# Edge rows scattered into three tables by one indirect store, a shorter first row group, weights on GpSimd's queue and 25 equal node chunks in a one-core graph kernel

## The chip, the cores and the metric

The kernel runs on one core of a Trainium2 chip. A core has five engines that run their own instruction streams and wait for each other by semaphores: TensorE (PE, matrix products), VectorE (DVE), ScalarE (ACT), GpSimd (POOL) and SyncE (SP, which only issues transfers here). Transfers between DRAM and the core's memory run on 16 DMA engines. The metric is the device time of one execution in microseconds.

## What is computed

A layer of a graph network with 12,500 nodes of 128 features and 400,000 edges sorted by target:

```python
centers = jnp.linspace(0.0, CUTOFF, NUM_RBF)                      # 50 centres, CUTOFF = 10
rbf = jnp.exp(-(distances[:, None] - centers) ** 2 / (2.0 * width * width))
cut = 0.5 * (jnp.cos(jnp.pi * distances / CUTOFF) + 1.0) * (distances <= CUTOFF).astype(h.dtype)
W = (jax.nn.silu(rbf @ fw1 + fb1) @ fw2 + fb2) * cut[:, None]
messages = (h[src] @ pw + pb) * W
agg = jax.ops.segment_sum(messages, dst, num_segments=num_atoms)
return h + (jax.nn.silu(agg @ mw1 + mb1) @ mw2 + mb2)
...
x = _layernorm(x + ref(x, edge_index, edge_weight, ...), axis=-1)
```

An edge longer than the cutoff adds nothing. The distances are spread evenly from 0 to 56.25, so that about 18 of 100 edges count ("near" edges).

## The kernel before

**Stages.** First the node table `proj_rows` = x @ pw + pb is computed in 25 slices of 512 nodes (the last has 212) and stored to DRAM: SP loads a slice into the ring `x_ring` (8 places, L400), TensorE turns it (L753) and multiplies it (L761), ScalarE copies twice (L634, L652) and puts the bias (L639), SP stores it (L433). When all are stored SP raises `proj_table`. Then a loop runs over 564 tiles of 128 near edges, four tiles making a macro (141 macros). At the end come the last node chunks.

**One macro of the loop.** GpSimd gathers the 128 projected rows of each tile by an indirect DMA (`gather_tile`, L575), into one of four slots; macro m waits until the message of macro m - 4 has been read. TensorE makes `ps_h` from the radial functions (L789), ScalarE applies the silu (`act_t`, L679), TensorE makes the filter `ps_w` (L795, L798), VectorE multiplies it with the gathered rows (`message`, L1177), TensorE sums the messages into windows of 64 targets by a product with `member` (L807, member made by VectorE at L1171), and VectorE adds the four windows to `agg` (L1193).

**Radial functions.** For a unit of 16 tiles SP loads the distances from `tile_dist` in DRAM, spread over 64 partitions in each half (`dist_bc`, L406), and ScalarE makes the square (L671) and the exponential (L674) two macros ahead of the unit; exponential and silu each need a load of ScalarE's function table.

**Near edges.** The 400,000 edges lie as 640 rows of 625, in five groups of 128 rows. For a group VectorE marks the far edges (L974 to L985) and closes the gaps in each row by shifts of 1, 2, 4, ... 512 columns (`shift_by`: three masked copies a step, L996 and twice L998), pairs distance and packed node numbers (`pair_up`, L1003, L1004), and the 128 rows of 640 pairs go to `pair_rows` in DRAM. Then every tile of the group must find its 128 edges: TensorE sums the counts, the ends of the rows go to `row_ends`, an indirect lookup reads four ends for each tile (`quad`, L561), VectorE works out addresses, and three indirect gathers (`piece`, L569) bring what the tile takes from up to three rows; VectorE selects (L1061 to L1068), stores the distances to `tile_dist`, and makes the tables of sources, targets and cutoff values that the loop reads. The first group is prepared ahead of the loop (`prepare_first`), the others in it, a step per macro, in an order set by the constants `N_...` and counted from `start_of(k)`.

**Nodes.** When all edges of a chunk of 512 nodes are summed (the macro numbers `NODE_AFTER`), the node network runs on it (L820, L686, L826, L829), then residual, statistics and normalisation (L1201 to L1232, L695). Chunks 22, 23 and 24 close after the loop; the last has 212 nodes.

Order on each engine is written out by hand; nothing reorders it. GpSimd's instructions, for example, run in the order of this loop:

```python
for m in range(MACROS):
    prepare(m)
    ...
    if m >= SLOT_MACROS:
        pool.wait_ge(main.msg_ready, m - SLOT_MACROS + 1)
    for t in range(MACRO):
        gather_tile(src_tab[k % 2], c + t, MACRO * (m % SLOT_MACROS) + t, main.gathered[m % SLOT_MACROS])
```

Of the kernel before, what the change touches and what calls it, by code (L numbers as in the profile page):

```python
# [12 lines left out]
P = 128  # L13
# [3 lines left out]
EDGE_COLS = 625  # L17
ROWS = EDGES // EDGE_COLS
ROW_GROUPS = ROWS // P
ROW_SLOTS = -(-EDGE_COLS // P) * P  # L20
STEPS = EDGE_COLS.bit_length()
# [3 lines left out]
FAR = 2 * CUTOFF  # L25
NO_NODE = 65536.0
NO_ROW = 1.0e6
# [14 lines left out]
UNITS = -(-TILES // UNIT)  # L42
SLOT_MACROS = 4
# [3 lines left out]
def group_of(m):  # L47
# [13 lines left out]
CHUNK_NODES = P * CHUNK  # L61
CHUNKS = -(-NODES // CHUNK_NODES)

NODE_AFTER = (30, 42, 51, 58, 65, 71, 76, 81, 86, 91, 95, 99, 103, 107, 111, 114, 118, 121, 125, 128, 131, 134,
              137, 139, 141)


ENDING = CHUNKS - 3  # L70
# [19 lines left out]

N_DROP, N_SHIFT0, N_PAIR = 0, 3, 3 + STEPS
N_SPREAD, N_ENDS, N_FIND, N_ADDRESS = 3, 5, 6, 9
N_SELECT, N_ANGLE, N_COSINE, N_ROWS, N_TABLES = 18, 19, 20, 21, 23
# [7 lines left out]
def chunk_nodes(i):  # L101

    n = min(CHUNK_NODES, NODES - i % CHUNKS * CHUNK_NODES)
    return n, n // CHUNK


def is_last(i):

    return i % CHUNKS == CHUNKS - 1


def parts_of(i):


    n = chunk_nodes(i)[1]
    return [(0, n)] if n % 16 == 0 else [(0, n // 16 * 16), (n // 16 * 16, n)]


def transfers(i):

    return sum(len(parts_of(j)) for j in range(i % RING, i + 1, RING))
# [11 lines left out]
def build(nc, x, src, dst, edge_weight, fw1, fb1, fw2, fb2, pw, pb, mw1, mb1, mw2, mb2, out):  # L133
    ctx = ExitStack()
    with ctx:
# [7 lines left out]
        pair_rows = nc.dram_tensor("pair_rows", (ROWS * ROW_SLOTS, 2), I32).ap()  # L143
        row_ends = nc.dram_tensor("row_ends", (ROWS + 8, 1), F32).ap()
        tile_dist = nc.dram_tensor("tile_dist", (UNITS * UNIT, P), F32).ap()

        pairs_of_row = pair_rows.rearrange("(r s) c -> r (s c)", s=ROW_SLOTS)
        ends_flat = row_ends.rearrange("r a -> a r")
        edge_tiles = [a.rearrange("(t s) -> t s", s=P) for a in (edge_weight, src, dst)]
        edge_rows = [a.rearrange("(r c) -> r c", c=EDGE_COLS) for a in (edge_weight, src, dst)]  # L150

        def rows_of(table, i):
            first, n = i % CHUNKS * CHUNK_NODES, chunk_nodes(i)[0]
            return table[first:first + n, :].rearrange("(p j) f -> p (j f)", j=CHUNK)
# [7 lines left out]
        upto = sb("upto", [P, P])  # L162
# [9 lines left out]
        next_row_i = sb("next_row_i", [P, 3], I32)  # L172
        next_row = sb("next_row", [P, 3])
        no_ends = sb("no_ends", [1, ROWS + 8])
# [15 lines left out]

        near_dist = sb("near_dist", [P, 2, ROW_SLOTS])
        near_ids = sb("near_ids", [P, ROW_SLOTS], I32)
        src_in = sb("src_in", [P, EDGE_COLS], I32)
        dst_in = sb("dst_in", [P, EDGE_COLS], I32)
        pairs = sb("pairs", [P, ROW_SLOTS, 2], I32)
        pairs_f = pairs.bitcast(F32)
        drop = sb("drop", [P, EDGE_COLS])
        dropped = sb("dropped", [P, EDGE_COLS])
        move = sb("move", [P, EDGE_COLS], I16)
        moves_now = sb("moves_now", [P, EDGE_COLS], I16)  # L200
        ones_cols = sb("ones_cols", [P, EDGE_COLS])
        counts = sb("counts", [P, ROW_GROUPS])
        before = sb("before", [P, ROW_GROUPS + 1])
        spread = sb("spread", [P, P])
        ends = sb("ends", [P, ROWS])
        ended = sb("ended", [P, ROWS])
        row_at = sb("row_at", [P, 1])
        row_at_i = sb("row_at_i", [P, 1], I32)
        quad = sb("quad", [P, 4])
        splits = sb("splits", [P, 4])  # L210
        row_start = sb("row_start", [P, 1])
        address = sb("address", [P, 3])
        address_i = sb("address_i", [P, 3], I32)
        left = sb("left", [P, 1])
        held = sb("held", [P, 1])
        worse = sb("worse", [P, 1])
        bad = sb("bad", [P, 1])
# [1174 lines left out]
```

## Time and profile before

| | us |
|---|---|
| median of 3 runs (lowest to highest) | 1002.75 (1001.04 to 1005.72) |
| the profiled execution | 1008.3 |
| its span in the trace | 1006.6 |
| TensorE busy in the span | 634.4 (63 %) |
| VectorE busy | 577.7 (57 %) |
| GpSimd busy | 574.4 (57 %) |
| ScalarE busy | 356.4 (35 %) |

The span is the time from the first to the last instruction in the trace of one execution; the execution's own time is a little longer. Busy times count instructions that compute or, on GpSimd, that issue an indirect DMA, and shares are means over stages that have different limits. A wait is put down to the event that came last by the profile ("remote" is an event whose sender the view does not name); the ends of matmuls are modelled.

### The profile page before, as it was taken

The numbers are of one execution on the slowest core, as the hardware profiler recorded it, in microseconds if no ns is written. First come the engines' busy times: TensorE is split into PE (matmuls) and PEld (weight loads), VectorE is DVE, ScalarE is ACT, GpSimd is POOL, SyncE is SP. The second block draws the span as 40 slices with busy tenths as digits, with TensorE's granted clock in tenths as the row PEclk, the third lists the DMA queues.
The fourth block names the chain that finished last, engine by engine and source line by source line (L and its number), as shares of the span: only waits on it lengthen the run. The fifth ranks groups of instructions, "written<-read, shape, count | busy, mean of one in ns | idle before, by whom it ended". The sixth has DMA issues, their size and how long they took to land.

```text
span 1006.6 us, 12094 instructions
## 1 busy us (share of the span) xinstructions
PE 634.4 (63%) x3572; PEld 542.0 (54%) x3572; DVE 577.7 (57%) x2138; ACT 356.4 (35%) x486; POOL 574.4 (57%) x639
## 2 busy tenths in 40 slices
PE   6845664746757476675737757575747667656384
PEld 5734554645646455564635646464636566546373
DVE  5765843657954554795547449762835346433347
ACT  5983122222223223322431433152324433523253
POOL 4056665666666566666556566566646566565440
PEclk9967777787777797697878879596977779777788
DMA  7961632321315322131443313151422433251111
GB/s 257 329 150 44 165 116 64 84 65 43 82 45 139 83 71 63 42 80 44 133 118 95 82 45 80 39 156 50 106 56 66 129 79 69 71 139 45 32 58 69
DMA packets 56911, 92.65 MB, mean 92 GB/s; under 512 B 12996, under 2 KB 32260, under 8 KB 56840
## 3 DMA queue, kind: packets, MB, share of 16 engines
q1 hardware_dynamic: 37576, 52.14, 17.6%
q0 software_dynamic: 19168, 39.68, 16.5%
q8 instruction: 30, 0.49, 0.2%
q14 instruction: 41, 0.34, 0.1%
q10 hardware_dynamic: 96, 0.00, 0.0%
HBM read 75.40 MB, written 16.37 MB: 91 GB/s over the span
## 4 chain that ended last, share of the span: by engine, by line
DVE 30%; another core or an unknown queue 25%; PE 22%; issue 12%; ACT 7%; DVEq 2%; DMA 2%; POOL 0%; SPq 0%; POOLq 0%
PE ps_w L798 6%; PE ps_sum L807 6%; DVE agg L1193 5%; PE ps_h L789 5%; DVE message L1177 4%; DVE near_dist L998 3%; DVE near_ids L998 3%; DVE member L1171 2%; PE ps_w L795 2%; DVE move L996 2%; ACT act_t L679 1%; PE ps_node L829 1%; ACT L679 1%; ACT L674 1%
## 5 line engine op out<-in xcount | busy, mean ns | idle before, releaser
L575 POOL DMA_INDIRECT gathered<-proj_rows,src_tab x564 | 545.0, 966 | 332.0 <-DVE message L1177 170.0
L1177 DVE TENSOR_TENSOR message<-ps_w,gathered 128x512 f32<-128x512 f32 x141 | 97.5, 692 | 258.2 <-remote 134.4
L807 PE MATMUL ps_sum<-member,message 128*128 128x64 f32 x1128 | 179.8, 312 | 93.3 <-DVE message L1177 61.6
L807 PEld LDWEIGHTS ps_sum<-member,message 128*128 128x128 f32 x1128 | 172.1, 232 | 102.9 <-DVE message L1177 68.3
L679 ACT ACTIVATE act_t<-ps_h 128x512 f32<-128x512 f32 x141 | 81.5, 595 | 405.3 <-remote 233.8
L795 PE MATMUL ps_w<-bias_rhs,one_lanes 128*128 128x512 bf16 x141 | 65.1, 462 | 219.6 <-ACT act_t L679 171.4
L798 PEld LDWEIGHTS ps_w<-fw_sb,act_t 128*128 128x128 f32 x1128 | 187.5, 236 | 19.9 <-issue 4.9
L1193 DVE TENSOR_TENSOR agg<-agg,ps_sum 128x64 f32 x564 | 122.5, 217 | 119.5 <-remote 83.2
L789 PE MATMUL ps_h<-rbf,fw_halves 128*128 128x256 f32 x564 | 177.3, 440 | 18.0 <-issue 18.0
L798 PE MATMUL ps_w<-fw_sb,act_t 128*128 128x128 f32 x1128 | 185.9, 319 | 0.1
L1171 DVE TENSOR_SCALAR member<-iota_f,dst_tab,cut_tab 128x64 f32<-128x64 f32 x564 | 179.3, 328 | 0.9 <-issue 0.8
L795 PEld LDWEIGHTS ps_w<-bias_rhs,one_lanes 128*128 128x128 bf16 x141 | 14.8, 105 | 249.8 <-ACT act_t L679 189.9
L789 PEld LDWEIGHTS ps_h<-rbf,fw_halves 128*128 128x128 f32 x564 | 114.5, 221 | 42.3 <-issue 31.3
L686 ACT ACTIVATE node_act<-ps_node,mb_col 128x512 f32<-128x512 f32 (+1 forms) x24 | 16.2, 677 | 218.2 <-remote 106.1
L679 ACT ACT_TABLE_LOAD x36 | 46.2, 1283 | 0.6
L674 ACT ACT_TABLE_LOAD x35 | 44.9, 1283 | 0.6
L671 ACT ACTIVATE square<-dist_bc,rbf_shift,rbf_scale 128x1024 f32<-128x1024 f32 x36 | 44.4, 1233 | 0.0
L695 ACT ACTIVATE x_ring<-x_ring,shift,rstd 128x128 f32<-128x128 f32 x96 | 39.1, 484 | 4.6 <-DVEq L1225 4.6
L674 ACT ACTIVATE rbf<-square 128x1024 f32<-128x1024 f32 x36 | 38.0, 1057 | 0.4
L998 DVE COPY_PREDICATED near_dist<-moves_now,near_dist 128x624 f32<-128x624 int16 (+9 forms) x50 | 37.3, 747 | 0.2
L998 DVE COPY_PREDICATED near_ids<-moves_now,near_ids 128x624 int32<-128x624 int16 (+9 forms) x50 | 37.2, 744 | 0.0
L996 DVE COPY_PREDICATED move<-moves_now,move 128x624 int16<-128x624 int16 (+8 forms) x45 | 34.4, 764 | 1.5
(154 smaller groups left out, 486.3 us busy)
## 6 DMA issues: line engine op xcount, KB each, us to landing
dist_bc<-tile_dist SPq DMA_DIRECT2D x70, 256.0 KB
x_ring<-in_x SPq DMA_DIRECT2D x48, 256.0 KB, 5.0
gathered<-proj_rows,src_tab POOLq DMA_INDIRECT x564
proj_rows<-x_ring SPq DMA_DIRECT2D x24, 256.0 KB, 4.3
out_nodes<-x_ring SPq DMA_DIRECT2D x24, 256.0 KB
pair_rows<-pairs SPq DMA_DIRECT2D x4, 640.0 KB
near_dist<-in_edge_weight SPq DMA_DIRECT2D x5, 312.5 KB
src_in<-in_src SPq DMA_DIRECT2D x5, 312.5 KB
```

The lines of the kernel that those rows point to most:

```text
L575: nc.gpsimd.indirect_dma_start(out=gathered[:, slot, :], out_offset=None, in_=proj, in_offset=bass.IndirectOffsetOnAxis(ap=table[:, c:c + ...
L674: nc.scalar.activation(rbf[:, parity, :, :], square[:, :], ACT.Exp, scale=-1.0 / (2.0 * WIDTH * WIDTH)).then_inc(p.rbf_ready, 1)
L679: nc.scalar.activation(act_t[:, parity, :], ps_h[parity][:, :], ACT.Silu).then_inc(p.act_ready, 1)
L789: last = nc.tensor.matmul(ps_h[n % 2][:, 256 * half:256 * half + 256], fw1_halves[:, half, :], rbf[:, parity, n % MACRO, :], start=True, s ...
L795: nc.tensor.matmul(ps_w[n % 2][:, :], one_lanes[:, 0:P], bias_rhs[:, FB2, :, :], start=True, stop=False, skip_group_check=True)
L798: last = nc.tensor.matmul(ps_w[n % 2][:, t * P:(t + 1) * P], act_t[:, n % 2, t * P:(t + 1) * P], fw2_sb[:, :], start=False, stop=True, ski ...
L807: last = nc.tensor.matmul(ps_sum[m % 2][:, WINDOW * t:WINDOW * (t + 1)], message[:, m % 2, t * P:(t + 1) * P], member[:, m % 2, t, :], sta ...
L996: step(V.copy_predicated(move[:, 0:keep], moves_now[:, s:EDGE_COLS], move[:, s:EDGE_COLS]))
L998: step(V.copy_predicated(kept[:, 0:keep], moves_now[:, s:EDGE_COLS], kept[:, s:EDGE_COLS]))
L1171: V.tensor_scalar(member[:, m % 2, t, :], iota_f[:, 0:WINDOW], dst_tab[k % 2][:, c:c + 1], cut_tab[k % 2][:, c:c + 1], ALU.is_equal, ALU.mult)
L1177: V.tensor_tensor(message[:, n % 2, :], ps_w[n % 2][:, :], gathered[:, MACRO * slot:MACRO * (slot + 1), :].rearrange("p t f -> p (t f)"), ...
L1193: V.tensor_tensor(agg[:, bass.ds(start, WINDOW)], agg[:, bass.ds(start, WINDOW)], ps_sum[m % 2][:, WINDOW * t:WINDOW * (t + 1)], ALU.add). ...
```

## The change

- The edge rows are no longer all 625 long. Group 0 has rows of 509, groups 1 to 3 of 660, group 4 of 636, and of each row only 144 (group 0) or 192 places are kept and stored. Group 0 takes 9 shift steps for 10.
- The near edges of each row are written straight to where they belong: one indirect store per group, by GpSimd, puts row r at its place in one of three tables (r mod 3) that have a place for every tile edge. The tables are emptied beforehand; a row's tail may run over the empty places behind it, and the next rows stand in the other tables. A tile is then read with three plain loads and merged by OR (node numbers) and minimum (distances). The store of `pair_rows`, `row_ends`, the quad lookup, the three piece gathers and the selection go.
- SP loads x first and the first edges behind; the eight weight loads move to GpSimd's queue; the second group's edges are loaded after the projection loop, ahead of the signal `proj_table`; group 0's distances are stored by SP.
- The distances are spread over 51 partitions in each half for 64; ScalarE clears `dist_bc` once at the start.
- Node chunks have 500 nodes (125 rows of four), 25 of them equal, with transfers of 125 rows in one piece. Only the last two close behind the last message, for three.
- The last unit has one macro, and its radial functions are now made for that alone, at macro 136 for 138. The groups start at tiles 0, 88, 200, 316 and 436.

The core of the diff:

```diff
-EDGE_COLS = 625
+ROW_COLS = (509, 660, 660, 660, 636)
+KEPT = (144, 192, 192, 192, 192)
+THIRDS = 3
-GROUP_STARTS = (0, 96, 208, 320, 436, TILES)
+GROUP_STARTS = (0, 88, 200, 316, 436, TILES)
-N_SPREAD, N_ENDS, N_FIND, N_ADDRESS = 3, 5, 6, 9
-N_SELECT, N_ANGLE, N_COSINE, N_ROWS, N_TABLES = 18, 19, 20, 21, 23
+N_COUNT, N_ADDRESS, N_CHECK, N_LOAD = 3, 5, 7, 15
+N_SELECT, N_ANGLE, N_COSINE, N_ROWS, N_TABLES = 17, 18, 19, 20, 22
...
+            def load_pieces(k):
+                sp.wait_ge(rows_stored, 16 * (k + 1))
+                for c in range(THIRDS):
+                    sp.dma_start(pieces[c][:, :, :].rearrange("p s c -> p (s c)"),
+                                 table_part(c, GROUP_STARTS[k], P)).then_inc(pieces_loaded, 16)
...
-                    sp.dma_start(dist_bc[64 * half:64 * half + 64, parity, 0:macros, :],
-                                 v.rearrange("m t s -> m (t s)").partition_broadcast(64)).then_inc(loaded[parity], 16)
+                    sp.dma_start(dist_bc[64 * half:64 * half + RBF + 1, parity, 0:macros, :],
+                                 v.rearrange("m t s -> m (t s)").partition_broadcast(RBF + 1))\
+                      .then_inc(loaded[parity], 16)
...
+            def scatter_rows(g):
+                pool.wait_ge(addressed, g + 1)
+                pool.wait_ge(compacted, g + 1)
                 nc.gpsimd.indirect_dma_start(
-                    out=quad[:, :], out_offset=None, in_=row_ends,
-                    in_offset=bass.IndirectOffsetOnAxis(ap=row_at_i[:, 0:1], axis=0)).then_inc(quad_loaded, 16)
...
+                    out=slot_tables, out_offset=bass.IndirectOffsetOnAxis(ap=address_i[:, 0:1], axis=0),
+                    in_=pairs[:, 0:KEPT[g], :].rearrange("p s c -> p (s c)"), in_offset=None).then_inc(rows_stored, 16)
...
-                if m % MACRO == 2 and unit < UNITS:
-                    radial(main, unit, unit % 2, 32 * (unit // 2 + 1))
+                if unit < UNITS and m % MACRO == (2 if unit + 1 < UNITS else 0):
+                    radial(main, unit, unit % 2, 32 * (unit // 2 + 1), min(MACRO, MACROS - MACRO * unit))
...
-                keep = EDGE_COLS - s
+                keep = min(cols - s, KEPT[g]) if s >= 256 else cols - s
...
+                done(V.scalar_tensor_tensor(out=row_ids[:, :], in0=pieces[0][:, :, 1], scalar=0, in1=pieces[1][:, :, 1],
+                                            op0=ALU.logical_shift_left, op1=ALU.bitwise_or))
...
+                done(V.tensor_tensor(row_dist[:, :], pieces_f[0][:, :, 0], pieces_f[1][:, :, 0], ALU.min))
```

How it moves instructions, at three places. On GpSimd, from the first group's preparation to the gathers of the fourth group, before (each row is a line of the kernel, what it does, the shape, and how often it stands in a row; `gathered` are the tiles' gathers):

```order
L561 DMA quad<-row_ends,row_at_i 128x4
L584 DMA pair_rows<-pairs 128x1280
L569 DMA piece<-pair_rows,address_i 128x256 x3
L588 DMA tile_dist<-row_dist 96x128
L575 DMA gathered<-proj_rows,src_tab 128x128 x28
L561 DMA quad<-row_ends,row_at_i 128x4
L575 DMA gathered<-proj_rows,src_tab 128x128 x32
L569 DMA piece<-pair_rows,address_i 128x256 x3
L575 DMA gathered<-proj_rows,src_tab 128x128 x64
```

On GpSimd at the same place after (`slot_tables` are the three tables):

```order
L585 DMA slot_tables<-pairs,address_i 217344x2
L598 DMA piece<-slot_tables 128x256 x3
L590 DMA gathered<-proj_rows,src_tab 128x128 x60
L585 DMA slot_tables<-pairs,address_i 217344x2
L590 DMA gathered<-proj_rows,src_tab 128x128 x88
```

Four indirect DMAs per group have become one, which stands where the pieces stood.

On SP, from the end of the projection to the second group's preparation, before (`proj_rows<-x_ring` stores slices, `x_ring<-in_x` loads node rows again for the residual):

```order
L433 DMA proj_rows<-x_ring 128x512 x5
L433 DMA proj_rows<-x_ring 48x512
L433 DMA proj_rows<-x_ring 5x512
L406 DMA dist_bc<-tile_dist 64x4x256 x6
L390 DMA row_ends<-ends 1x128
L406 DMA dist_bc<-tile_dist 64x4x256 x2
L400 DMA x_ring<-in_x 128x512 x8
```

On SP at the same place after:

```order
L444 DMA proj_rows<-x_ring 128x512 x5
L444 DMA proj_rows<-x_ring 48x512
L444 DMA proj_rows<-x_ring 5x512
L398 DMA near_dist<-in_edge_weight 128x660
L399 DMA src_in<-in_src 128x660
L400 DMA dst_in<-in_dst 128x660
L415 DMA tile_dist<-row_dist 88x128
L426 DMA dist_bc<-tile_dist 51x4x256 x6
L410 DMA slot_tables<-emptied 128x876 x3
L426 DMA dist_bc<-tile_dist 51x4x256 x2
L475 DMA x_ring<-in_x 125x512 x8
```

Three edge loads now follow the slices' stores, the distance store has come to SP, and the emptying of the tables' rest stands behind the loads of three units.

On ScalarE, from the last unit's radial functions to the end, before (`act_t` is the silu of a macro, `node_act` that of a node chunk):

```order
L671 ACTIVATE square<-dist_bc,rbf_shift,rbf_scale 128x1024
L674 ACT_TABLE_LOAD
L674 ACTIVATE rbf<-square 128x1024
L679 ACT_TABLE_LOAD
L679 ACTIVATE act_t<-ps_h 128x512
L695 ACTIVATE x_ring<-x_ring,shift,rstd 128x128 x4
L679 ACTIVATE act_t<-ps_h 128x512
L695 ACTIVATE x_ring<-x_ring,shift,rstd 128x128 x4
L686 ACTIVATE node_act<-ps_node,mb_col 128x512
L679 ACTIVATE act_t<-ps_h 128x512
```

On ScalarE from the last unit's radial functions on after:

```order
L689 ACTIVATE square<-dist_bc,rbf_shift,rbf_scale 128x256
L692 ACT_TABLE_LOAD
L692 ACTIVATE rbf<-square 128x256
L697 ACT_TABLE_LOAD
L697 ACTIVATE act_t<-ps_h 128x512
L711 ACTIVATE x_ring<-x_ring,shift,rstd 125x128 x4
L697 ACTIVATE act_t<-ps_h 128x512
L711 ACTIVATE x_ring<-x_ring,shift,rstd 125x128 x4
L703 ACTIVATE node_act<-ps_node,mb_col 128x500
L697 ACTIVATE act_t<-ps_h 128x512 x3
```

Five silus of macros now follow the last table load, for three, and the square has a quarter of the columns.

## Rows read from the trace of the kernel before

**Rows 1.** Busy time by stage: start:end, length, engines, TensorE's clock, DMA share, GB/s.

```profile
core 0: us, PE busy (x) PEld busy (x) DVE busy (x) ACT busy (x) POOL busy (x), PEclk, DMA share, GB/s
0.00:61.40 61.40, 42.96 (x307) 37.42 (x307) 38.88 (x99) 46.67 (x79) 14.27 (x60) 0.96 0.79 265
61.40:976.10 914.70, 576.00 (x3162) 492.42 (x3163) 518.25 (x1941) 294.95 (x377) 560.15 (x580) 0.78 0.32 81
976.10:1006.60 30.50, 15.47 (x105) 12.18 (x103) 20.55 (x101) 14.79 (x32) 0.00 (x0) 0.88 0.18 63
```

**Rows 2.** Waits of the whole span: who <- for what: us, times, longest.

```profile
ACT act_t L679 <- remote: 233.8, 30, 19.2
POOL gathered L575 <- DVE message L1177: 170.0, 53, 11.8
POOL gathered L575 <- issue: 159.0, 510, 1.9
DVE message L1177 <- remote: 134.4, 31, 8.8
...
POOL quad L561 <- DVEq L1026: 15.8, 4, 4.4
```

**Rows 3.** Costliest groups: line, operation, count | busy, mean ns | idle before, releaser.

```profile
L575 POOL DMA_INDIRECT gathered<-proj_rows,src_tab x564 | 545.0, 966 | 332.0 <-DVE message L1177 170.0
...
L671 ACT ACTIVATE square<-dist_bc,rbf_shift,rbf_scale 128x1024 f32<-128x1024 f32 x36 | 44.4, 1233 | 0.0
...
L998 DVE COPY_PREDICATED near_dist<-moves_now,near_dist 128x624 f32<-128x624 int16 (+9 forms) x50 | 37.3, 747 | 0.2
```

**Rows 4.** Timeline, loop: start, us, engine, line, operation, count [idle before, releaser].

```profile
139.18 1.08 PE L789 MATMUL ps_h<-rbf,fw_halves 128*128 128x256 f32 x4
...
153.16 0.95 POOL L569 DMA_INDIRECT piece<-pair_rows,address_i  x1 [0.30 <-issue]
157.25 1.09 ACT L679 ACTIVATE act_t<-ps_h 128x512 f32<-128x512 f32 x2 [19.22 <-remote]
157.35 0.69 DVE L1177 TENSOR_TENSOR message<-ps_w,gathered 128x512 f32<-128x512 f32 x1 [4.79 <-remote]
...
158.31 0.94 POOL L575 DMA_INDIRECT gathered<-proj_rows,src_tab  x1 [4.21 <-DVE message L1177]
```

**Rows 5.** Timeline and chain of waits, start of the program to the first gather.

```profile
41.60 0.58 POOL L584 DMA_DIRECT2D pair_rows<-pairs  x1 [19.81 <-DVEq L1005]
49.49 1.00 POOL L569 DMA_INDIRECT piece<-pair_rows,address_i  x1 [7.31 <-DMA pair_rows<-pairs]
...
52.07 3.37 DMA piece<-pair_rows,address_i
...
54.83 0.59 ACT L652 ACTIVATE x_ring<-ps_w 53x512 f32<-53x512 f32 x1 [0.51 <-PE ps_w L761]
55.46 0.48 DVE L1061 TENSOR_SCALAR from_next<-iota_f,splits 128x128 int32<-128x128 f32 x2 [9.80 <-DMA piece<-pair_rows,address_i]
...
55.82 0.34 SPq L433 DMA_DIRECT2D proj_rows<-x_ring  x1
...
61.38 1.07 POOL L575 DMA_INDIRECT gathered<-proj_rows,src_tab  x1 [3.03 <-DVEq L1081]
```

**Rows 6.** Timeline, closing stage.

```profile
973.18 1.23 ACT L671 ACTIVATE square<-dist_bc,rbf_shift,rbf_scale 128x1024 f32<-128x1024 f32 x1
...
978.09 0.60 ACT L679 ACTIVATE act_t<-ps_h 128x512 f32<-128x512 f32 x1
...
980.06 0.69 DVE L1177 TENSOR_TENSOR message<-ps_w,gathered 128x512 f32<-128x512 f32 x1 [2.92 <-PE ps_w L798]
...
990.43 1.10 PE L807 MATMUL ps_sum<-member,message 128*128 128x64 f32 x8 [0.43 <-DVE message L1177]
...
991.67 1.28 DVE L1193 TENSOR_TENSOR agg<-agg,ps_sum 128x64 f32 x4 [0.70 <-PE ps_sum L807]
...
998.07 0.68 DVE L1201 SCALAR_TENSOR_TENSOR x_ring<-x_ring,ps_node 53x512 f32<-53x512 f32 x1 [0.21 <-DVE shift L1223]
```

**Rows 7.** The page's list of DMA queues: packets, MB, share of 16 engines.

```profile
q1 hardware_dynamic: 37576, 52.14, 17.6%
```

More of the change, by code:

```diff
@@ L202, in build @@
+        move = sb("move", [P, MAX_COLS], I16)
+        moves_now = sb("moves_now", [P, MAX_COLS], I16)
+        ones_cols = sb("ones_cols", [P, MAX_COLS])
         counts = sb("counts", [P, ROW_GROUPS])
         before = sb("before", [P, ROW_GROUPS + 1])
[L204 to L210, printed above, removed]
@@ L222, in build @@
+        pieces_f = [piece.bitcast(F32) for piece in pieces]
+        row_ids = sb("row_ids", [P, P], I32)
         row_dist = sb("row_dist", [P, P])
@@ L468, in nodes @@
                     at, place = rooted(i)
-                    if i < ENDING and m == at + 4 + place:
+                    if i < LAST - 2 and m == at + 4 + place:
                         store_out(i)
@@ L482, in _ @@
                 load_unit(unit, unit % 2, main.dist_loaded, min(MACRO, MACROS - MACRO * unit))
+                if unit == 2:
+                    empty_rest()
                 if unit == 3:
@@ L701, in nodes @@
                     at, place = rooted(i)
-                    if i < ENDING and m == at + 3 + place:
+                    if i < LAST - 2 and m == at + 3 + place:
                         normalise(i)
-                    if i <= ENDING and m == after + 2:
+                    if i < LAST and m == after + 2:
                         node_silu(i)
@@ L834, in nodes @@
             def nodes(m):
-                for i, after in enumerate(NODE_AFTER[:ENDING + 1]):
+                for i, after in enumerate(NODE_AFTER[:LAST]):
                     if m == after + 3:
@@ L1000, in pair_up, with mark_kept @@
+                step(V.copy_predicated(near_ids[:, 0:keep], moves_now[:, s:s + keep], near_ids[:, s:s + keep]))
+            def mark_kept(g):
+                n = KEPT[g]
+                step(V.tensor_scalar(behind[:, 0:n], iota_f[:, 0:n], counts[:, g:g + 1], FAR, ALU.is_ge, ALU.mult))
+                step(V.tensor_scalar(within[:, 0:n], iota_f[:, 0:n], counts[:, g:g + 1], -1.0, ALU.is_lt, ALU.mult))
             def pair_up(g):
-                wait_stored(dve, first_rows_stored, rows_stored, g)
+                n = KEPT[g]
+                if g > 0:
+                    dve.wait_ge(rows_stored, 16 * g)
@@ L1002, in pair_up @@
                 settle()
-                step(V.tensor_scalar(pairs[:, :, 1], near_ids[:, :], 0, None, ALU.bitwise_or))
-                done(V.tensor_copy(pairs_f[:, :, 0], near_dist[:, g % 2, :]))
+                V.scalar_tensor_tensor(out=pairs[:, 0:n, 1], in0=within[:, 0:n], scalar=0, in1=near_ids[:, 0:n],
+                                       op0=ALU.logical_shift_left, op1=ALU.bitwise_and)
+                done(V.tensor_tensor(pairs_f[:, 0:n, 0], near_dist[:, g % 2, 0:n], behind[:, 0:n], ALU.max))
@@ L1227, in normalise @@
             def normalise(i):
[L1229 removed]
                 for t in range(CHUNK):
[L1231 to L1233 removed]
+                    row = ring_of(i, 0, CHUNK_ROWS)[:, t * P:(t + 1) * P]
+                    last = V.tensor_scalar(row, row, rstd[0:CHUNK_ROWS, i % RING, t:t + 1],
+                                           shift[0:CHUNK_ROWS, i % RING, t:t + 1], ALU.mult, ALU.add)
                 last.then_inc(last_normed, 1)
             def nodes(m):
[L1237 removed]
+                for i, after in enumerate(NODE_AFTER[:LAST - 1]):
                     if m == after + 4:
```

572 lines of the change are left out of this document (269 added, 303 removed).

## The prediction

> **What bounds the kernel now.** I read the views from the outside in: busy time by stage, the waits summed over the span, and then the timeline at the places where the waits are longest.
>
> The span has three stages [rows 1]: 61.4 us in which the node table is projected and the first group of edge rows is prepared, 914.7 us from the first gather to the last, and 30.5 us of closing work without any gather. In the long stage no engine is full: TensorE 63 %, VectorE 57 %, GpSimd 61 %. GpSimd issues 580 indirect DMAs there (564 gathers, 4 quads, 12 pieces). A gather takes 0.966 us [rows 3], and between two that wait for nothing lie 159.0/510 = 0.31 us [rows 2], so 580 x 1.28 = 740 us of the 914.7 is GpSimd's own period; of the rest, 170.0 us is its wait for a message to free a slot, 53 times [rows 2].
>
> That wait looks like TensorE's fault, since VectorE and ScalarE wait long for something the view calls remote (233.8 us before the silu, 134.4 us before the message [rows 2]). The timeline says otherwise [rows 4]: the four matmuls into ps_h are over at 140.26, and ScalarE, which waits for nothing else, takes them up at 157.25. GpSimd issued without pause until 154.11; 3.1 us later ScalarE and VectorE both start within 0.1 us of each other, after 19.22 and 4.79 us of waiting. Where GpSimd issues nothing, in the closing stage, the same hand-over from TensorE to VectorE costs 0.1 us: matmuls over at 991.53, the add at 991.67 [rows 6]. My reading is that in this trace TensorE's results become visible only once a run of indirect DMAs has ended, so that the loop alternates: GpSimd fills its slots, the others catch up in a burst, GpSimd goes on. Then GpSimd's count of DMAs sets the length of the loop, at 914.7/580 = 1.58 us each with the waits.
>
> **Start.** The first gather at 61.38 waits for the source table of group 0 [rows 5]. Its chain is: row store by GpSimd at 41.60, released by VectorE; pieces gathered from 49.49; merge on VectorE at 55.46 after 9.80 us of waiting. The projection was over earlier: ScalarE's last copy ends at 55.42, its store is issued until 56.16. The change shortens this chain. One of the three masked copies costs 37.3/5 = 7.5 us a group [rows 3], so a group has some 22 us of them; 509 for 625 columns and one step fewer take off about 5 us, the smaller pairing half of one, the edges' later place on SP's queue adds about 2: the rows are ready near 38 for 41.6. Scatter and three loads are priced from 3.4 us (the chain's last piece gather, 52.07 to 55.44) to 7.3 us (the wait for the row store) each [rows 5]: with 3 us of issues the pieces are there between 48 and 55.6. The merge (two ORs, two minima) and the table's turn, already inside the projection loop, take 3 us. So group 0 is ready between 51 and 58.6, I take 54, and the projection table is late next: about 57.5 before (the last issue's end and 1.3 us), 1.5 us earlier because x is now ahead of the edges on SP's queue, 1 us later because three edge loads now stand ahead of SP's signal. I take 57: **-4 us**; bounds 0 (scatter and loads slower than the store) and -7 (the projection itself gains from a queue with fewer loads in it). The new clearing of dist_bc on ScalarE and the weights on GpSimd's queue lie beside the first load of x and the wait for the compaction (19.81 us of idle on GpSimd at 41.60 [rows 5]) and cost nothing; without that cover eight issues at 0.58 us are 5 us.
>
> **Loop.** GpSimd issues 564 gathers and 4 scatters, 12 indirect DMAs fewer. At its bare period that is 12 x 1.28 = -15 us, at the period with waits 12 x 1.58 = -19. The four quad lookups also wait 15.8 us for VectorE [rows 2]. These waits mostly break a run of issues in which the others catch up anyway, so I count 2 of them: **-17 us**. Bounds: 0 if the message side has a length of its own, -15 - 15.8 = -31 if the quad waits were pure loss. The scatter itself is priced as a piece gather, 0.95 us [rows 4]: no row shows an indirect store. Added waits: GpSimd's scatter waits for the compaction, as the pieces did; SP's piece loads wait for the scatter to land, with the distance store and the next broadcast loads queued behind it, and the squares that use those have never idled (36 squares, 0.0 us [rows 3]). VectorE's merge comes three macros after the scatter, some 19 us at 914.7/141 = 6.5 us a macro, against 7.3 + 2 + 7.3 = 17 us for store and loads: it just fits, and what it may miss is in the next term.
>
> **VectorE, emptying, contention.** Three later groups are 660 columns wide, and one 636, against 625: 5 % more of three copies per step, of which one costs 37.3 us in five groups [rows 3], so under 5 us in all, less what the last shifts (at most 192 columns kept) and the shorter pairing give back, on an engine 43 % idle. 1.35 MB of emptying goes out on SP behind unit 2. Also here: late pieces, four times a few us at worst. I take **+2 us**, bounds -3 and +5.
>
> **End.** The last unit's square, table loads, exponential and table load stand between macros 138 and 139, when gathers are almost over: ScalarE starts the square at 973.18 and the next silu at 978.09, 4.9 us, and the next message follows at 980.06, after 2.92 us of waiting [rows 6]. Four macros earlier, and a quarter as wide, this lies under GpSimd's issuing. One chunk fewer closes after the last message: before, VectorE had the statistics of two chunks and a pair of roots (5.1 us, 992.95 to 998.07) ahead of the last residual, now those of one, about 1.9 us less; the last chunk has 500 columns for 212, 0.7 us more on TensorE and ScalarE. **-6 us**; bounds -2 and -8.
>
> **Sum.** The profiled run took 1008.3 us, 1.7 more than its span. -4 - 17 + 2 - 6 = -25, so 983.3 beside that run. It lay 5.5 us above the median of 1002.75, so the median I predict is **978 us**.
>
> **Rivals.**
>
> B. The loop is not bound by GpSimd. What speaks for it: the matmul ends are modelled, and TensorE may really be at work in the gaps. Against: two engines released at the same moment at the end of a run of issues, at 157.25 and 157.35, after waits of quite different length [rows 4]. Then -17 becomes 0 and the start's 4 us may stay: 1008.3 - 10 - 5.5 = 992. The Trainium skill, "Perfetto Trace Analysis", section "Summary: the profiler window per engine type", lists TensorE's end as an estimate and the semaphore's propagation as hidden; by that page the 17 us between 140.26 and 157.25 could lie on either side. The trace bears on it only through the coincidence with GpSimd's issues.
>
> C. The distance loads of 51 partitions for 64, or the chunk loads of 125 rows, go to few DMA engines. Such a load is 2 x 51 x 4 = 408 packets; a packet of that queue takes 17.6 % x 16 x 1006.6 us / 37576 = 75 ns on the mean [rows 7]: 1.9 us over 16 engines, 10.2 over three. In the loop the squares never idled for their loads [rows 3], so only units 0 and 1, whose loads come right before use, would feel it: 6 us, 984 us. The Trainium skill, "DMA: Bandwidth & Descriptors", section "Why a DMA increments its semaphore by 16 and not by 1", says that a transfer is shared over the largest number up to 16 that divides its slowest dimension: three for 51, five for 125, sixteen for 64 and 128. No row here shows a load of 51 rows; by that rule this case holds, and I give it the chance it has as a delay that reaches the path.
>
> D. No change: start and loop gains are handed back, since the next burst only comes when the message side is through, and the end loses its 4.9 us to another wait (the radial at macro 136 now delays silu 136 instead). For it: 170.0 us of waiting for messages could grow. Against: runs of issues get shorter, not longer. 1000 us.
>
> E. Slower. The scatter goes to a table with rows of 8 bytes; if it is issued per slot (144 or 192 x 128 = 18,432 or 24,576 pieces) and not per row (128), at the gather's 966 ns / 128 = 7.5 ns each a scatter holds GpSimd for 139 or 185 us, five times, and the kernel is far beyond 1,600 us. It decides from about 5 us more per scatter, where five of them eat 25 us. Against: the piece gathers read the same kind of table in 0.95 us [rows 4]. That the change doesn't do what it says (a row count out of its bounds, and the general path runs) would also be far slower; the counts leave a wide margin (on the mean 117 near edges of 660, room for 192).
>
> **How the numbers follow.** Forecast 0.56 (978), B 0.16 (992), C 0.10 (984), D 0.10 (1000), E 0.05, the rest 0.03. The forecast's own bounds, all at once, are 1008.3 - 49 - 5.5 = 954 and 1008.3 + 3 - 5.5 = 1006; ends together are unlikely, so 962 to 992 for it alone, and with B, C and half of D 962 to 1000. A measurement of this kernel tells about 0.5 %, 5 us, from no change: faster needs under 997.7. The forecast, C and nearly all of B are faster, 0.82; D is mostly the same, 0.10; E, the rest and a little of D are slower, 0.08.
>
> **What would show it.** The first gather near 57, and what releases it. 568 indirect DMAs in the loop, the scatters at about 1 us. The long waits for remote as before, ending 2 to 4 us after a run of GpSimd's issues. No square waiting for dist_bc after unit 1; no merge waiting for pieces. No square after the last gather. Wrong would be: a loop no shorter than 910 us, which is B or D by whether the waits for messages grew; a scatter of many us, which is E.

## The result and the profile after

The changed kernel took 960.99 us (median of 10 runs, 952.3 to 964.8) beside 1001.0 us for the kernel before (10 runs): ratio 0.958, interval 0.954 to 0.962. The forecast was 978 us and 962 to 1000, so the direction was right and the size too small: 25 us were forecast, 40 came. Chips differ by some 2 % (the kernel before took 1001 us on one and 1017 to 1025 on others), so everything below is given as a ratio to the kernel before on the same chip; 0.01 is 10 us. Two repeats of the changed kernel, on other chips, gave 0.9501 (0.9448 to 0.9554) and 0.9508 (0.9453 to 0.9563); the first stood beside e6, e7 and b1 below, the second beside u1 and the versions with five and six slots. The other runs have no run of the changed kernel on their chip; they are set against the 0.950 to 0.958 of these three, a span of 8 us, so that smaller costs can't be told there.

> The changed kernel itself again, as the measure for the runs beside it: 0.958 of before.

Busy time by stage of the changed kernel, whose profiled execution took 960.7 us (span 958.9), in the columns of [rows 1]:

```profile
0.00:55.40 55.40, 40.46 (x311) 35.72 (x311) 34.30 (x100) 45.12 (x78) 16.18 (x68) 1.00 0.82 273
55.40:928.20 872.80, 581.56 (x3183) 495.23 (x3184) 506.80 (x1894) 302.65 (x388) 557.63 (x568) 0.79 0.31 82
928.20:958.90 30.70, 18.35 (x99) 14.34 (x97) 19.44 (x94) 9.96 (x22) 0.03 (x1) 0.72 0.28 54
```

Set beside [rows 1]: the start is 6.0 us shorter, the loop 41.9, the end 0.2 longer. (The profiled execution of before, 1008.3, lay 7 us above its median of 1001.0, so this pair shows 47.6 us where the medians show 40.) GpSimd's column holds the expected 568 DMAs for 580, but its busy time fell by 2.5 us only, for a gather now takes 0.982 us on the mean for 0.966 [rows 3]. That is no chance of one execution: in all traces of the changed kernel and of its variants below the mean is 0.975 to 0.984, in the three of the kernel before and its variants 0.966 to 0.971, and 564 times 0.016 us is 9 us. Why is open. What the loop lost is mostly idle time of GpSimd: 914.7 - 560.2 = 354.5 us before, 872.8 - 557.6 = 315.2 now. The waits below show where: 25.5 us less for messages and 15.8 less for the quad lookup, against 10.4 more between one gather and the next.

The waits over the span, in the columns of [rows 2]:

```profile
ACT act_t L697 <- remote: 226.1, 35, 17.8
POOL gathered L590 <- issue: 169.4, 514, 4.6
DVE message L1195 <- remote: 163.8, 36, 8.5
POOL gathered L590 <- DVE message L1195: 144.5, 49, 6.8
...
POOL gathered L590 <- SPq L451: 14.2, 1, 14.2
...
ACT square L689 <- DMA dist_bc<-tile_dist: 5.8, 3, 4.1
```

Two things are to be seen. The quad's line of 15.8 us is gone, of which the forecast had counted 2. And the longest wait of GpSimd for a message fell from 11.8 us [rows 2] to 6.8: something had stopped it now and then for three times its usual 3 us, and no longer does. That second thing is what the forecast did not have.

GpSimd's stores, from its groups by line (busy, mean ns, idle before):

```profile
L585 POOL DMA_INDIRECT slot_tables<-pairs,address_i x5 | 5.1, 1016 | 15.3 <-DVEq L1044 14.1 <-issue 1.2
```

The indirect store takes 1.016 us, like a gather. So it is not issued per slot, which rival E put at 139 us or more.

The start, GpSimd's and VectorE's timelines, in the columns of [rows 4]:

```profile
34.38 1.06 POOL L585 DMA_INDIRECT slot_tables<-pairs,address_i  x1 [14.09 <-DVEq L1044]
39.54 1.66 POOL L598 DMA_DIRECT2D piece<-slot_tables  x3 [4.10 <-DMA slot_tables<-pairs,address_i]
...
46.83 0.29 DVE L1079 SCALAR_TENSOR_TENSOR row_ids<-piece 128x128 int32<-128x128 int32 x1 [9.05 <-DMA piece<-slot_tables]
...
51.14 0.25 DVE L1099 CAST src_tab<-ps_rows 128x88 int32<-128x88 f32 x1 [0.19 <-PE ps_rows L793]
...
55.44 0.99 POOL L590 DMA_INDIRECT gathered<-proj_rows,src_tab  x1 [14.25 <-SPq L451]
```

The rows are ready at 34.4 for 41.6, the pieces are merged from 46.83 for 55.46 [rows 5], the sources' table is done at 51.4, and the first gather at 55.44 now waits for SP's signal that the projection is stored, as the forecast had it.

### The profile page after: what moved, and what is told of

It reads as the page before. It is cut to its first block, busy times and chain, and to the rows that moved or that the text cites. A ratio compares the mean times of both kernels' runs of the same rounds, so it can differ in the third digit from the quotient of the medians.

```text
span 958.9 us, 12060 instructions
## 1 busy us (share of the span) xinstructions
PE 640.4 (67%) x3592; PEld 545.3 (57%) x3592; DVE 560.5 (58%) x2085; ACT 357.7 (37%) x487; POOL 573.8 (60%) x636
## 4 chain that ended last, share of the span: by engine, by line
PE 27%; another core or an unknown queue 25%; issue 17%; ACT 14%; DVE 11%; DMA 5%; DVEq 1%; SPq 0%
PE ps_w L817 8%; PE ps_sum L826 7%; PE ps_h L808 7%; ACT act_t L697 3%; PE ps_w L814 2%; DVE agg L1211 2%; DVE message L1195 2%; ACT x_ring L711 2%; DMA dist_bc<-tile_dist 2%; ACT L697 2%; ACT L692 2%; ACT square L689 2%; DMA proj_rows<-x_ring 2%; ACT rbf L692 1%
## 5 line engine op out<-in xcount | busy, mean ns | idle before, releaser
L590 POOL DMA_INDIRECT gathered<-proj_rows,src_tab x564 | 553.6, 982 | 328.2 <-issue 169.4
L808 PE MATMUL ps_h<-rbf,fw_halves 128*128 128x256 f32 x564 | 179.7, 445 | 25.1 <-issue 24.8
L703 ACT ACTIVATE node_act<-ps_node,mb_col 128x500 f32<-128x500 f32 x24 | 16.2, 677 | 216.9 <-remote 118.8
L689 ACT ACTIVATE square<-dist_bc,rbf_shift,rbf_scale 128x1024 f32<-128x1024 f32 (+1 forms) x36 | 43.9, 1218 | 10.5 <-DMA dist_bc<-tile_dist 5.8
L711 ACT ACTIVATE x_ring<-x_ring,shift,rstd 125x128 f32<-125x128 f32 x96 | 39.2, 483 | 1.5 <-DVEq L1243 1.5
L692 ACT ACTIVATE rbf<-square 128x1024 f32<-128x1024 f32 (+1 forms) x36 | 37.4, 1039 | 0.4
L1028 DVE COPY_PREDICATED near_dist<-moves_now,near_dist 128x628 f32<-128x628 int16 (+25 forms) x49 | 36.2, 739 | 0.2
L1029 DVE COPY_PREDICATED near_ids<-moves_now,near_ids 128x628 int32<-128x628 int16 (+25 forms) x49 | 35.7, 728 | 0.0
L1027 DVE COPY_PREDICATED move<-moves_now,move 128x628 int16<-128x628 int16 (+23 forms) x44 | 33.8, 769 | 1.5
```

Of the source, the lines that this page charges most:

```text
L590: nc.gpsimd.indirect_dma_start(out=gathered[:, slot, :], out_offset=None, in_=proj, in_offset=bass.IndirectOffsetOnAxis(ap=table[:, c:c + ...
L689: nc.scalar.activation(square[:, 0:n], dist_bc[:, parity, 0:macros, :].rearrange("p m s -> p (m s)"), ACT.Square, bias=rbf_shift[:, 0:1], ...
L692: nc.scalar.activation(rbf[:, parity, 0:macros, :].rearrange("p m s -> p (m s)"), square[:, 0:n], ACT.Exp, scale=-1.0 / (2.0 * WIDTH * WID ...
L711: last = nc.scalar.activation(row, row, ACT.Identity, scale=rstd[0:CHUNK_ROWS, i % RING, t:t + 1], bias=shift[0:CHUNK_ROWS, i % RING, t:t ...
L808: last = nc.tensor.matmul(ps_h[n % 2][:, 256 * half:256 * half + 256], fw1_halves[:, half, :], rbf[:, parity, n % MACRO, :], start=True, s ...
```

## Where the further gain came from

The long stops of the kernel before were followed to their place. Its timeline at the stop of 8.9 us, TensorE's product for a node chunk, then ScalarE, VectorE and GpSimd:

```profile
731.10 1.08 PE L820 MATMUL ps_node<-agg,mw_sb 128*128 128x512 f32 x2
...
739.86 0.94 POOL L575 DMA_INDIRECT gathered<-proj_rows,src_tab  x1 [0.30 <-issue]
740.26 0.69 ACT L686 ACTIVATE node_act<-ps_node,mb_col 128x512 f32<-128x512 f32 x1 [14.11 <-remote]
740.84 1.23 ACT L671 ACTIVATE square<-dist_bc,rbf_shift,rbf_scale 128x1024 f32<-128x1024 f32 x1
742.09 1.28 ACT L674 ACT_TABLE_LOAD   x1
...
743.38 1.06 ACT L674 ACTIVATE rbf<-square 128x1024 f32<-128x1024 f32 x1
744.46 1.28 ACT L679 ACT_TABLE_LOAD   x1
745.75 1.08 ACT L679 ACTIVATE act_t<-ps_h 128x512 f32<-128x512 f32 x2
748.76 0.69 DVE L1177 TENSOR_TENSOR message<-ps_w,gathered 128x512 f32<-128x512 f32 x1 [11.09 <-PE ps_w L798]
749.72 0.94 POOL L575 DMA_INDIRECT gathered<-proj_rows,src_tab  x1 [8.91 <-DVE message L1177]
```

This is macro 102. ScalarE's next work is the silu of a node chunk. It waits 14.11 us for TensorE's product, which by the modelled ends was complete at 732.18 and is taken up at 740.26; GpSimd issues gathers all that time, as in the forecast's reading of the late hand-over. Behind it in ScalarE's order stand the radial functions of the next unit, 4.9 us of square, exponential and two table loads, and behind these the silu of the macro for whose message GpSimd waits. While ScalarE waits for the chunk, it could do the radial functions (the square starts without a wait of its own), but they are behind in line; half a microsecond after the chunk is taken up GpSimd has run out of free slots (740.80), and all of it comes now. The silu of chunk i is done two macros after NODE_AFTER[i], and the radial functions stand before each macro that is 2 mod 4. So a chunk that starts at a macro 3 mod 4 is taken up right ahead of them. The table of before has nine such entries (51, 71, 91, 95, 99, 103, 107, 111, 131), and a tenth, 139, with no radial functions behind it; the changed one has three, of which two (75, 123) still lie ahead of radial functions.

In this trace two of the nine entries end in a stop above 7 us: 99, shown above, and 131, where the longest stop of all lies:

```profile
949.49 0.69 ACT L686 ACTIVATE node_act<-ps_node,mb_col 128x512 f32<-128x512 f32 x1 [15.60 <-remote]
950.07 1.23 ACT L671 ACTIVATE square<-dist_bc,rbf_shift,rbf_scale 128x1024 f32<-128x1024 f32 x1
```

```profile
958.94 0.94 POOL L575 DMA_INDIRECT gathered<-proj_rows,src_tab  x1 [11.78 <-DVE message L1177]
```

I call this theory N. It competes with two others for the gain: that GpSimd's fewer DMAs and waits are worth more than 17 us (theory Q for the quad's wait), or that VectorE's lighter work (506.8 us in the loop for 518.3) reaches the path.

**Node table of before in the changed kernel** (up to macro 111), and **the two remaining entries moved off**:

```diff
-NODE_AFTER = (30, 41, 50, 57, 64, 70, 75, 80, 85, 90, 94, 98, 102, 106, 109, 113,
+NODE_AFTER = (30, 42, 51, 58, 65, 71, 76, 81, 86, 91, 95, 99, 103, 107, 111, 113,
```

> The changed kernel (0.950 and 0.958 of before in two comparisons) with the node chunks started after the macros of before up to macro 111: 51, 71, 91, 95, 99, 103, 107 and 111, each 3 mod 4, in place of 50, 70, 75, 90, 94, 98, 102, 106 and the like. Theory N (a chunk's silu, which ScalarE takes up two macros later and which waits for TensorE's late product, stands right ahead of a unit's radial functions when the macro is 3 mod 4, so that 4.9 us of square, exponential and table loads come only when GpSimd has stopped already): the long stops of 7 to 12 us come back, 15 to 30 us, 0.970 to 0.985. If the place of the node work does not matter: 0.955.

> The changed kernel with its two remaining chunks at such a macro (75 and 123) started one macro later. Theory N: at most two long stops less, 0 to 8 us, 0.947 to 0.955.

Measured 0.9592 (0.9542 to 0.9642) and 0.9488 (0.9442 to 0.9534), on the same chip. The old macros cost 10 us against the version with no entry left, 8 against the repeats of the changed kernel and 1 against its first pair. That is less than theory N expected; the 0.955 expected if the place does not matter lies inside the interval, and the run's own trace has no stop for a message above 5.1 us. So in the changed kernel this run alone does not show the theory. The last two entries are worth nothing that can be told.

**The kernel before with nine entries moved**, and nothing else:

```diff
-NODE_AFTER = (30, 42, 51, 58, 65, 71, 76, 81, 86, 91, 95, 99, 103, 107, 111, 114, 118, 121, 125, 128, 131, 134,
+NODE_AFTER = (30, 42, 52, 58, 65, 72, 76, 81, 86, 92, 96, 100, 104, 108, 112, 114, 118, 121, 125, 128, 132, 134,
```

> The kernel before with one table changed: the nine chunks that started after a macro 3 mod 4 start one macro later. Theory N: four stops of 9 to 12 us in its trace shrink to the usual 3, 20 to 30 us less, 0.970 to 0.980. If the place of the node work does not matter: 1.00.

Measured 0.9856 (0.9809 to 0.9903): 14 us from a table of numbers alone, two thirds of the lower end of what was expected. ScalarE at the same unit in that run:

```profile
725.11 0.69 ACT L686 ACTIVATE node_act<-ps_node,mb_col 128x512 f32<-128x512 f32 x1 [5.82 <-PE ps_node L820]
725.69 1.08 ACT L679 ACTIVATE act_t<-ps_h 128x512 f32<-128x512 f32 x2
734.43 0.60 ACT L679 ACTIVATE act_t<-ps_h 128x512 f32<-128x512 f32 x1 [7.66 <-PE ps_h L789]
734.92 1.23 ACT L671 ACTIVATE square<-dist_bc,rbf_shift,rbf_scale 128x1024 f32<-128x1024 f32 x1
```

The chunk's silu and the radial functions are now 9 us apart, and GpSimd's longest wait for a message is 7.7 us for 11.8; neither of the two stops shown above is left. (The four stops that the expectation names are not in the trace of before, which has these two.) On the kernel before the theory holds. Why the same kind of move is worth 14 us there and between 1 and 10 in the changed kernel is not shown; that it depends on where GpSimd's stops happen to fall is a guess, which the runs with all parts undone, below, support.

**GpSimd's DMAs and the quad's wait.** First twelve gathers of rows that nobody reads put back, then the same with the wait, then seventy:

```diff
+                    if n == 10:
+                        gather_spare(m - 1)
                     if n == N_PAIR + 5:
                         ...
                         scatter_rows(k)
+                        gather_spare(m - 1)
+                        gather_spare(m - 1)
```

> The changed kernel with 12 indirect DMAs put back on GpSimd in the loop: for each of the four later groups one more gather where the quad lookup stood and two more behind the scatter, of rows nobody reads, with no wait that is not long over. Theory A (GpSimd's issuing is the loop's own length): 12 x 1.28 to 12 x 1.54 = 15 to 18 us above the changed kernel's 961, so 976 to 979. Rival B (the loop is bound by the messages, the fewer DMAs bought nothing): 961 to 964.

> The changed kernel with the 12 spare gathers, and the first of each three now waits, as the quad lookup did, for VectorE to have done its sixth preparation step of the group (behind the message and a shift step). Theory Q: 10 to 16 us above the same kernel without that wait (0.962 of before), 0.972 to 0.978. The forecast's view: 0.964.

> The changed kernel with one more gather, of rows nobody reads, behind every second macro's four: 70 more. Theory A: 70 x 1.28 to 70 x 1.54 = 90 to 108 us more, 1051 to 1069. Rival B: GpSimd's 144 us of waits for messages take them up, 961 to 990.

Measured 0.9622 (0.9562 to 0.9682), 0.9679 (0.9629 to 0.9729) and 1.0438 (1.0361 to 1.0516). Seventy more cost 1.0438 - 0.958 = 0.086, 86 us, or 93 against 0.9508: 1.23 to 1.33 us each, about what a gather and its gap take on GpSimd. So the waits for messages don't take up further gathers, and rival B is out. Twelve more decide nothing by themselves: they cost 4 to 12 us, less than the 15 to 18 that the same reading expected, and against the first pair they lie where rival B put them. Twelve with the wait cost 18 us against the changed kernel on the same chip (0.9501), which is what the forecast had put on both together. In the trace the wait alone is as long as that:

```profile
POOL gathered L593 <- issue: 156.8, 508, 1.1
POOL gathered L593 <- DVE message L1218: 153.6, 54, 6.9
POOL spare L605 <- DVEq L1187: 18.0, 4, 5.3
```

12 x 1.28 + 18.0 = 33 us were put in and 18 came out, so a part of what was put in does fall where GpSimd would have stopped anyway. The mirror image, the quad lookup of the kernel before one macro later, so that it need not wait:

```diff
-N_SPREAD, N_ENDS, N_FIND, N_ADDRESS = 3, 5, 6, 9
+N_SPREAD, N_ENDS, N_FIND, N_ADDRESS = 3, 5, 6, 10
-                    if n == N_FIND + 4:
+                    if n == N_FIND + 5:
```

> The kernel before with one thing moved: GpSimd's quad lookup one macro later (and VectorE's use of it one macro later), so that the gathers of its macro wait for a message that comes after the lookup's input. Theory Q (the four quad waits, 15.8 us, were a loss of GpSimd's own, since they came on top of the message wait of the same macro): 12 to 16 us less, 0.985 to 0.988 of before. The forecast's view (they fall in waits that come anyway, 2 us): 0.995 to 1.0.

0.9919 (0.9875 to 0.9962): 8 us, between the two views.

**VectorE.** Two spare operations in every macro:

```diff
+                V.tensor_scalar(spare[:, m % 8, 0:WINDOW], iota_f[:, 0:WINDOW], 1.0, None, ALU.mult)
+                V.tensor_scalar(spare[:, m % 8, WINDOW:P], iota_f[:, 0:WINDOW], 1.0, None, ALU.mult)
```

> The changed kernel (0.951 of before) with two spare VectorE operations of some 0.2 to 0.3 us in every macro, about 60 to 80 us of work in all that nobody reads. If VectorE is off the path of the loop, as the forecast took it: 0.951 to 0.955. If its work reaches the path in full: 1.01 or more; in between, the share is what 11 us less of it are worth.

0.9537 (0.9459 to 0.9615). 280 operations, 0.22 us each, are 61 us of work (45 us of the span, as they overlap); against 0.9508 they cost 3 us, within the interval. VectorE is off the path, and by this its 11 us less brought 2 us at the most.

**The parts that the forecast named besides.** The last unit's radial functions late and four macros wide again, equal rows of 625 with the old group starts, and 64 partitions for the distances:

```diff
-                if unit < UNITS and m % MACRO == (2 if unit + 1 < UNITS else 0):
-                    radial(main, unit, unit % 2, 32 * (unit // 2 + 1), min(MACRO, MACROS - MACRO * unit))
+                if unit < UNITS and m % MACRO == 2:
+                    radial(main, unit, unit % 2, 32 * (unit // 2 + 1))
...
-ROW_COLS = (509, 660, 660, 660, 636)
+ROW_COLS = (625, 625, 625, 625, 625)
...
-                                 v.rearrange("m t s -> m (t s)").partition_broadcast(RBF + 1))\
+                                 v.rearrange("m t s -> m (t s)").partition_broadcast(64))\
```

> The changed kernel with the last unit's radial functions four macros wide and at macro 138 again. The forecast's term for the end: 4.9 us more, 966. If the closing stage has other waits anyway: 961.

> The changed kernel with five equal groups of rows of 625 (192 places kept) and the groups' first tiles of before. My term for the start says the first gather comes some 4 us later: 0.962 of before. If the shorter first group buys nothing, as the projection sets the first gather anyway: 0.958.

> The changed kernel with the distances spread over 64 partitions in each half again, for 51. The forecast's rival C (51 rows go to few DMA engines, which delays the first units): 6 us less, 0.948. If the loads are early enough anyway: 0.955.

Measured 0.9547 (0.948 to 0.9614), 0.9542 (0.9492 to 0.9592) and 0.956 (0.9513 to 0.9607): none of the three can be told from the changed kernel.

The 64 partitions do show in the trace, at the start of the loop. In the first repeat of the changed kernel the first unit's distances take 9.76 us to land; in the profiled execution of the changed kernel ScalarE waits for them, while in e5 no square waits for its load:

```profile
58.99 9.76 DMA dist_bc<-tile_dist
```

```profile
69.54 1.24 ACT L689 ACTIVATE square<-dist_bc,rbf_shift,rbf_scale 128x1024 f32<-128x1024 f32 x1 [4.11 <-DMA dist_bc<-tile_dist]
```

The trace's records of packets say why: with 51 rows the first unit's 408 packets of 1 KB lie between 59.7 and 68.1 us, with 2.7 under way at a time on the mean; with 64 rows (e5) its 512 packets lie between 58.9 and 61.5 us, with 12.5. So the delay of rival C is there, but undoing it gains nothing that can be told in the time of the kernel.

**All together.** The twelve DMAs with the wait, the old node table up to macro 111, equal rows and the old group starts in one kernel; then the late radial functions and the 64 partitions too:

> The changed kernel itself, as the measure for the runs beside it: 0.950 to 0.958 of before.

> The changed kernel with four things undone at once: 12 spare gathers with the quad's wait, node chunks up to macro 111 at the macros of before, equal rows of 625, groups starting where they did. If the parts found so far are the whole and add up: 18 + 4 to 14 + 3 us above the changed kernel, 0.98 to 0.99 of before, and the rest to 1.00 is measurement. If some 10 us or more have another cause (VectorE's and the queues' work of the old way to the pieces, the chunks of 500): 0.97 to 0.98.

> The kernel with four things undone (0.985 of before), and besides them the last unit's radial functions four macros wide at macro 138 and the distances on 64 partitions. If these two are nothing, as each alone was: 0.985. If they make up the rest: 0.995 to 1.0.

0.9854 (0.9798 to 0.991) and 0.9892 (0.9812 to 0.9972), beside 0.9508 for the changed kernel on the first one's chip. So four parts give back 35 us of 49, where one by one they cost 18, 1 to 10, and 4 at the most. With the twelve DMAs and the wait already back (e7, 0.9679), the old node table and the equal rows cost another 17 us, by runs on two chips whose repeats agree. And a stop of the kind that theory N describes is back, one of 11.9 us; the longest in e7 is 6.9 and in n1 5.1. ScalarE and GpSimd in the first of the two, at macro 54:

```profile
423.42 0.68 ACT L723 ACTIVATE node_act<-ps_node,mb_col 128x500 f32<-128x500 f32 x1 [19.43 <-remote]
424.00 1.23 ACT L709 ACTIVATE square<-dist_bc,rbf_shift,rbf_scale 128x1024 f32<-128x1024 f32 x1
...
428.90 1.08 ACT L717 ACTIVATE act_t<-ps_h 128x512 f32<-128x512 f32 x2
```

```profile
420.05 0.95 POOL L593 DMA_INDIRECT gathered<-proj_rows,src_tab  x1 [0.30 <-issue]
432.87 0.95 POOL L593 DMA_INDIRECT gathered<-proj_rows,src_tab  x1 [11.87 <-DVE message L1218]
```

The two further parts of the second cost 4 us, within the intervals. What is left to 1.00, some 11 to 15 us with an interval almost as wide, has no run of its own; the order of loads on SP and the chunks of 500 were not undone.

**More slots.** Eight slots, then five and six with the scatters moved to suit and no chunk ahead of radial functions in the middle of the loop.

```diff
-SLOT_MACROS = 4
+SLOT_MACROS = 8
```

> The changed kernel with eight gather slots for four: GpSimd may run eight macros ahead. My reading that the loop alternates (GpSimd fills its slots, the others only catch up when a run of issues has ended) expects half as many stops of some 3 us, 49 to about 25, and as much as 70 us less: 890 to 930; but runs of issues twice as long also keep the others waiting for 40 us at a time. If the waits for messages are instead the message side's own length, more slots change nothing: 955 to 965.

> The changed kernel with no node chunk at a macro 3 mod 4 in the middle of the loop, five gather slots, and the scatters one macro later on GpSimd to suit. If GpSimd's stops hang on the slots: 10 to 20 us less, 0.935 to 0.945. If not: 0.950.

> The same with six slots and the scatters two macros later. If GpSimd's stops hang on the slots: 15 to 35 us less, 0.92 to 0.94, less a wait for the second group's source table of 10 us or so. If not: 0.950 to 0.96.

Measured 1.0133 (1.0072 to 1.0195), 0.9525 (0.9462 to 0.9589) and 0.9579 (0.9521 to 0.9638). With eight slots GpSimd runs so far ahead that it waits for the preparation instead:

```profile
POOL gathered L590 <- DVE message L1195: 129.0, 43, 6.8
POOL slot_tables L585 <- DVEq L1044: 63.3, 5, 14.6
POOL gathered L590 <- DVEq L1100: 20.6, 1, 20.6
```

With six that is small, and still it waits 52 times for a message, no fewer than the 49 of the changed kernel with four:

```profile
POOL gathered L590 <- DVE message L1195: 154.1, 52, 7.0
...
POOL gathered L590 <- DVEq L1100: 6.0, 1, 6.0
```

So more slots are no gain, and the reading that GpSimd fills its slots and the others then catch up is not the whole: the number of stops does not hang on the slots. From stop to stop GpSimd issues 564/49 = 11.5 gathers with four slots, 10.8 with six and 13.1 with eight. What sets that length is open.

## Why the prediction missed, point by point

- **What bounds the kernel**: right in the main. A gather more costs 1.23 to 1.33 us of the whole (e2), the stops of some 3 us stay, and VectorE is off the path (d1). The picture of slots being filled is refuted by the runs with five to eight: the stops come after as many gathers as with four.
- **Start, -4**: 6 us in the trace to the first gather, released by the projection as said. The shorter first group's own part is small: with equal rows (e6) the kernel is 4 us slower than the repeats, within the interval. The rows were ready earlier than forecast (34.4 for 38).
- **Loop, -17**: e7 measures 18 for just these parts. The sum was right by luck more than by reason, for both halves are off: the quad's wait was put at 2 and measures 6 to 8 (e7 beside e1, and b1), the twelve DMAs were put at 15 and measure 4 to 12 (e1, by which comparison one takes).
- **VectorE, emptying, contention, +2**: no cost was found, neither for VectorE (d1) nor for 51 partitions (e5); the emptying has no run of its own.
- **End, -6**: missed. The closing stage is as long as before (30.7 for 30.5), and the late radial functions cost nothing (e4). Up to the last message it took 13.1 us for 13.6. With the radial functions in the way the first message behind the last gather had come 4.0 us after that gather's end (980.06 [rows 6], the stage starting at 976.10); without them it comes 3.7 us after it (931.87, the stage starting at 928.20). So, as far as these rows show, the forecast took 4.9 us off a place where ScalarE and VectorE came late anyway, as after other runs of gathers. From the last message on it took 17.6 us for 16.9, and here TensorE was slower: the sums of the last message took 1.97 us, after 2.66 us of idle and at a granted clock of 0.50 (1.2 GHz), where [rows 6] have 1.10 at 1.00 (2.4 GHz). Over the whole stage the granted clock was 0.72 for 0.88 [rows 1]. In two more profiles with the same closing work the stage took 32.4 us at 0.73 (the first repeat) and 28.6 at 0.80 (e7).

```profile
931.87 0.69 DVE L1195 TENSOR_TENSOR message<-ps_w,gathered 128x512 f32<-128x512 f32 x1
...
942.08 1.97 PE L826 MATMUL ps_sum<-member,message 128*128 128x64 f32 x8 [2.66 <-DVE message L1195]
...
945.98 1.93 PE L837 MATMUL ps_rows<-agg,mw_sb 128*128 128x500 f32 x2
```

- **The failed step** is one that the working lacks: under the change part by part, the 25 chunks were costed only for what closes at the end, and the table NODE_AFTER, which the diff changes in almost every entry, at nothing and without a word. It moves ScalarE's wait for a chunk away from the radial functions behind it. That is worth 14 us on the kernel before (n2); on the changed one it is not shown alone (n1: 1 to 10 us), but with the twelve DMAs and the wait put back it is the larger part of 17 us (u1 beside e7). The row that pointed there, GpSimd's longest wait of 11.8 us, was in the working's own view [rows 2] and was not followed. The end's -6 failed too, the other way. With -14 and without the -6 the sum would have been near -33; what the remaining 7 us to the measured 40 come from is open.
- **Rivals**: B is out by e2, C as a price by e5 (the squares waited 5.8 us for their loads, three times in all, 4.1 of it for the first unit, as C said, but 64 partitions are no faster), D by the result, E by the scatter's 1.016 us.

By the Trainium skill, "DMA: Bandwidth & Descriptors", section "Why a DMA increments its semaphore by 16 and not by 1", a load of 51 rows would be shared by three engines. The trace agrees: 2.7 of its packets were under way at a time on the mean, and the first unit's took 8.4 us where with 64 rows they took 2.6 (e5).

## What to carry to other kernels

Where instructions of one engine are placed by a table, cost each changed entry by what stands right behind it: a wait for a late result costs more when independent work that others need stands behind it (14 us for nine entries in the kernel before). Follow the longest wait of the bounding engine, not only the largest sum; here the two stops of three times the usual length or so led to the table. And an idle stretch in a waits view is worth less than its length when removed: here 33 us of DMAs and waits put in cost 18.

## What was not expected of the hardware

An indirect store of 128 rows to DRAM costs GpSimd the same microsecond as a gather (1.016 us for 0.982) and has landed 4.1 us after its issue ended. The distances of the first unit on 51 rows moved 2.7 packets at a time and took three times as long as on 64 rows with a quarter more bytes (8.4 us for 2.6). And the closing stage, with less to do for VectorE and ScalarE, came out no shorter: TensorE's granted clock was 0.72 there for 0.88 in the kernel before. What the clock alone cost was not tried.
